# A graph network's first layer: wide edge attributes summed by TensorE in VectorE's place

### What is the reference?

```python
def _L1_gnn_ref(x, edge_index, edge_attr, We, be, W1, b1, W2, b2):   # edge_attr: 50000 x 128
    src, dst = edge_index
    edge_agg = segment_sum(edge_attr @ We + be, dst)                 # the sum the change touches
    x_comb = concatenate([x, edge_agg], axis=-1)
    ...

def _L0_gnn_ref(x, edge_index, W, att_src, att_dst, ...):            # same phase of the kernel
    h = einsum('nd,hdf->nhf', x, W)
    alpha = leaky_relu(a_src[src] + a_dst[dst], 0.2)
    ...                                                              # softmax over a node's edges
    out = segment_sum(h[src] * alpha[:, :, None], dst) + bias
```

### What was edited?

PE sums a tile's masked attributes itself. For each slot, the 128 x 128 block of attributes is loaded as the stationary operand and the identity streams through it; all slots accumulate in PSUM, where the sum stands transposed, as the old PE transpose left it. The reduce on DVE, its two buffers and the transpose are gone.

```diff
-            def gather_sum(t):
-
-                for j, i in enumerate(TILE_PARTS[t]):
-                    n = PARTS[i][2]
-                    ve.wait_ge(s_msk, i + 1)
-                    if j == 0 and t >= 2:
-                        ve.wait_ge(s_at, t - 1)
-                    to = part[:, :] if j else agg[:, t % 2, :]
-                    m = nc.vector.tensor_reduce(to, attr[:, pat[i] * D:(pat[i] + n) * D].rearrange("p (s d) -> p d s", d=D),
-                                                AX.X, ALU.add)
-                    if j:
-                        link(m)
-                        m = nc.vector.tensor_tensor(agg[:, t % 2, :], agg[:, t % 2, :], part[:, :], ALU.add)
-                    m.then_inc(s_agg, 1)
-                    ve.wait_ge(s_agg, i + 1)
...
                     soften(t - 1)
-                    gather_sum(t - 1)
...
             def edges(t):
-                ac.wait_ge(s_at, t + 1)
+                ac.wait_ge(s_agg, TILE_PARTS[t][-1] + 1)
                 nc.scalar.copy(aggT[:, t % 2, :], pa[:, 0:P]).then_inc(s_ac, 1)
...
             def edges(t):
-                pe.wait_ge(s_agg, TILE_PARTS[t][-1] + 1)
+
                 if t:
                     pe.wait_ge(s_ae, t)
-                nc.tensor.transpose(pa[:, 0:P], agg[:, t % 2, :], K.ident[:, :]).then_inc(s_at, 1)
+                for j, i in enumerate(TILE_PARTS[t]):
+                    n = PARTS[i][2]
+                    pe.wait_ge(s_msk, i + 1)
+                    for k in range(n):
+                        m = nc.tensor.matmul(pa[:, 0:P], attr[:, (pat[i] + k) * D:(pat[i] + k + 1) * D], K.ident[:, :],
+                                             start=j == k == 0, stop=i == TILE_PARTS[t][-1] and k == n - 1,
+                                             skip_group_check=True)
+                    m.then_inc(s_agg, 1)
                 pe.wait_ge(s_ac, t + 1)
                 nc.tensor.matmul(pa[:, P:2 * P], aggT[:, t % 2, :], K.wew[:, :], start=True, stop=True,
                                  skip_group_check=True).then_inc(s_am, 1)
```

More of the change, by code:

```diff
@@ L652, in attention_layer @@
     s_acc, s_o, s_sq, s_st = B.sem("weighted_summed"), B.sem("output_ready"), B.sem("squared"), B.sem("sums_taken")
-    s_at, s_ac, s_am, s_ae = B.sem("agg_transposed"), B.sem("agg_copied"), B.sem("edge_projected"), B.sem("edge_kept")
+    s_ac, s_am, s_ae = B.sem("agg_copied"), B.sem("edge_projected"), B.sem("edge_kept")
     s_sh = B.sem("shift_summed")
@@ L671, in attention_layer @@
         G = B.sb("rows", [P, ROOM, D + 4], F32, ph)
-        agg = B.sb("agg", [P, 2, D], F32, ph)
-        part = B.sb("agg_part", [P, D], F32, ph)
         aggT = B.sb("aggT", [P, 2, P], F32, ph)
```

### Where does the old version spend its time?

How to read it: one execution, slowest core, us unless ns; L and a number is a source line. 1 busy time by engine, 2 the same in 40 slices (tenths; PEclk the granted TensorE clock), 3 DMA queues, 4 the chain that set the end, 5 groups by cost and what they waited for, 6 DMA issues and landing times. The chain is left out here.

```text
span 3793.1 us, 24229 instructions
## 1 busy us (share of the span) xinstructions
PE 1824.7 (48%) x6762; PEld 1051.9 (28%) x6763; DVE 2091.2 (55%) x4245; ACT 589.9 (16%) x1506; POOL 2522.3 (66%) x2660
## 2 busy tenths in 40 slices
PE   0245524552110114776776775875442454554653
PEld 0223312332000002443553443543221232221221
DVE  6657736765321334775886775886664676111111
ACT  0112213222000001221332221321000001000000
POOL 0267756761777776777774777774777574777776
PEclk9856656665555556887887887886665666676776
DMA  3343334331223221223221223222335332223221
GB/s 98 116 112 106 104 56 119 110 92 47 56 56 54 55 56 47 56 55 52 55 57 39 58 59 52 59 60 63 107 104 107 85 108 60 53 53 50 55 53 44
DMA packets 137561, 268.18 MB, mean 71 GB/s; under 512 B 50792, under 2 KB 82691, under 8 KB 135242
## 3 DMA queue, kind: packets, MB, share of 16 engines
q0 software_dynamic: 96096, 235.86, 26.1%
q1 hardware_dynamic: 40362, 20.09, 2.0%
q10 hardware_dynamic: 960, 10.60, 0.7%
HBM read 243.41 MB, written 22.95 MB: 70 GB/s over the span
## 5 line engine op out<-in xcount | busy, mean ns | idle before, releaser
L1314 POOL DMA_INDIRECT rows<-convolution_rows,sources x850 | 815.3, 959 | 310.0 <-issue 257.8
L156 POOL DMA_INDIRECT rows<-second_rows,sources x425 | 401.1, 944 | 213.1 <-issue 129.2
L156 POOL DMA_INDIRECT rows<-attention_rows,sources x425 | 402.7, 948 | 187.0 <-issue 128.6
L156 POOL DMA_INDIRECT rows<-last_rows,sources x425 | 401.2, 944 | 170.8 <-issue 129.2
L740 POOL DMA_INDIRECT rows<-first_rows,source_rows x425 | 403.3, 949 | 156.8 <-issue 128.0
L1814 DVE TENSOR_TENSOR rows<-rows,edge_weights 128x1024 f32<-128x1024 f32 (+6 forms) x65 | 66.7, 1026 | 443.8 <-DMA rows<-last_rows,sources 439.3
L1340 PE MATMUL node<-one_over_count,messages 128*128 128x128 f32 x1700 | 275.4, 339 | 54.9 <-ACT messages L1398 54.9
L1327 PE MATMUL message<-conv_edge_w,meta_T 128*128 128x512 f32 (+3 forms) x468 | 260.0, 641 | 86.7 <-DVE messages L1467 79.9
L1174 DVE TENSOR_REDUCE acc<-rows 128x128 f32<-128x1792 f32 (+15 forms) x25 | 94.8, 3792 | 359.4 <-DMA rows<-second_rows,sources 359.4
L1340 PEld LDWEIGHTS node<-one_over_count,messages 128*128 128x128 f32 x1700 | 271.4, 254 | 75.8 <-ACT messages L1398 71.2
L1785 PE MATMUL edge_weights<-L_edge_w,meta_T 128*128 128x512 f32 (+3 forms) x234 | 164.4, 842 | 235.9 <-DVE rows L1814 232.9
(11 more groups left out here) (389 smaller groups left out, 3591.2 us busy)
## 6 DMA issues: line engine op xcount, KB each, us to landing
rows<-convolution_rows,sources POOLq DMA_INDIRECT x850, 2.5
rows<-first_rows,source_rows POOLq DMA_INDIRECT x425, 2.6
rows<-second_rows,sources POOLq DMA_INDIRECT x425, 2.5
rows<-attention_rows,sources POOLq DMA_INDIRECT x425, 2.8
rows<-last_rows,sources POOLq DMA_INDIRECT x425, 2.5
edge_records<-records ACTq DMA_DIRECT2D x1, 6240.0 KB, 16.2
convolution_rows<-new_rows SPq DMA_DIRECT2D x50, 64.0 KB, 1.6
attention_rows<-new_rows SPq DMA_DIRECT2D x25, 128.0 KB, 1.7
```

Source lines behind the costliest of these rows:

```text
L156: nc.gpsimd.indirect_dma_start(out=G[:, at[t] + f - OFF[t], 0:width], out_offset=None, in_=table, in_offset=bass.IndirectOffsetOnAxis(ap=K ...
L1314: nc.gpsimd.indirect_dma_start(out=G[:, uat[u] + k, :], out_offset=None, in_=K.tb[i], in_offset=bass.IndirectOffsetOnAxis(ap=K.idx[:, f0 + ...
```

### How fast was the old version?

| what | value |
|---|---|
| median of 3 runs | 3793.95 us (3790.48 to 3794.61) |
| profiled execution: its own time, its span | 3794.69 us, 3793.1 us |
| busy over the span: PE, DVE, ACT, POOL | 1824.7, 2091.2, 589.9, 2522.3 us |
| stretch 231 to 505 us (tiles 0 to 11): PE, DVE, ACT, POOL busy; granted clock | 148.75, 187.04, 74.32, 193.00 us; 0.62 |
| stretch 505 to 597 us (the tile of 41 slots) | 16.50, 23.70, 13.81, 56.60 us; 0.56 |
| stretch 597 to 866 us (tiles 13 to 24) | 149.12, 188.40, 72.81, 183.18 us; 0.65 |

### What happened to the run time?

Run time went up by 2.1%.

The changed kernel took 3872.16 us (3869.01 to 3873.32) against 3792.48 us (3790.48 to 3794.61) of the kernel before: a ratio of 1.0208, 95% interval 1.0193 to 1.0222, 79.7 us slower. The profiled execution took 3873.15 us, its span is 3871.5 us, 78.4 us longer than before.

A forecast was written before the change was run, and what follows sets the result against it. The prediction took a loop through DVE and PE to pace the first layer's tiles. Products of 106 to 115 us, with -7, -6 and -20 us, were summed to about +80 us: 3874 us, range 3835 to 3908.

The forecast's parts named there:

- The reduce hides beside PE, so its loss brings nothing: First layer's tile loop: removing DVE's 4.04 us reduce lengthens its 2.03 us wait for the spread without shortening the loop.
- The products count in full: First layer's tile loop: 425 f32 products on PE, after the row sums and before the next spread, add their whole time.
- 0.25 to 0.27 us a product, 106 to 115 us: New PE products in the first layer: cost each and for all 425, with the clock mostly risen by then.
- -7 us for the transposes, -6 us behind the gathers of the 41 slots: PE in the first layer: 25 transposes go, -7 us; 24 products hide before the 41-slot tile, -6 us.
- The load behind the 41 slots waits about 10 us longer, beside the loop: Attribute load behind the 41-slot tile: about 10 us more waiting, adding nothing to the loop.
- The raised clock shortens the row sums by about 1 us a tile, -20 us: PE's row sums in the first layer: more PE work lifts the mean clock a little, about 1 us a tile, -20 us.
- The rival named in advance: Clock stays high through the whole first-layer loop, returning 80 to 90 us: about 3795 us; within 0.2% had chance 0.04.

### Why was the prediction right, and which term was off?

The kernel became slower by 79.7 us (ratio 1.0208, interval 1.0193 to 1.0222); 3874 us had been forecast, and 3872.16 us came. The main cause is PE's order: the 425 new products stand between a tile's row sums and the spread of the next source ids, the small bf16 products for which DVE waits. That is inside the loop of DVE and PE that paces the first layer, and the DVE reduce that they replace was not in that loop. With only the products added to the old kernel, the reduce and everything else left as it was, the time rose by 77.7 us, nearly all of the change. With the same products moved ahead of the row sums, where PE waits for DVE, and DVE's addition of the edge product moved ahead of its weighting, the kernel took 3782.5 us, 9.7 us less than the old one.

Point by point:

- *The reduce hides beside PE, so its loss brings nothing.* Right. DVE was ready 2.03 us ahead of the spread in spite of a 4.04 us reduce. With the reduce gone and 52 of 425 products left, the kernel took 9.0 us more, and not some 90 us less.
- *The products count in full.* Right. In the trace DVE's waits for the spread grew from 112.5 to 287.8 us, and the 18 products of one tile moved the spread 3.86 us further from the last weighted row (11.39 us against 7.53 us).
- *0.25 to 0.27 us a product, 106 to 115 us.* Slightly high: 99.7 us, 0.235 us each. The rows of a later layer that it was taken from (2.72 us for 11, 0.25 us each) were the right ones, since here the products follow long row sums and find the high clock.
- *-7 us for the transposes, -6 us behind the gathers of the 41 slots.* Right: 7.3 us, and DVE's wait there fell from 53.4 to 47.6 us.
- *The load behind the 41 slots waits about 10 us longer, beside the loop.* The wait was right: GpSimd's longest wait for the sum grew from 12.8 to 25.0 us. It stays a side matter in this change, as the added products give 77.7 us with the old release. But the release made late by itself costs the old kernel 7.1 us (ratio 1.0017, interval 1.0007 to 1.0026), so it isn't wholly beside the loop.
- *The raised clock shortens the row sums by about 1 us a tile, -20 us.* This step failed. (25 tiles at 1 us would also be 25 and not 20.) The mean granted clock did rise (0.63 to 0.68 in the first twelve tiles), but the row sums of 512 columns took 149.7 us where they had taken 150.0 us. The clock was high in the products themselves, which stand behind the row sums, and for a while after. It fell before the next row sums: between tiles 8 and 9 the products end at 443.4 us, the weight loads of the small products go from 0.13 to 0.25 us each between 449.8 and 452.5 us, and the row sums start at 461.37 us. In tile 9 the weight loads between the row sums come 0.86 us apart at first and 0.43 us apart at the end, the two levels of 1.2 and 2.4 GHz. The mean rose because the new work ran at the high level, and the old work hardly gained.

What stood in place of that -20 us is smaller pieces, read from the traces and not isolated by a run. The products were 99.7 us and not about 110. The other small products and row sums got about 3 us shorter in all. And PE's waits for ACT's copies outside the tile of 41 slots went from 6.4 us to nothing (64.2 us in four waits, 57.8 us of them at that tile, became one wait of 52.1 us at that tile). ACT also waited less for late attribute loads (92.6 us before, 65.6 us after); that the slower loop gave the loads more time is an argument, not shown. 99.7 - 7.3 - 5.8 - 3 - 6.4 is 77 us, against 74.8 us by which the phase ends later; the last 3.6 us of the profiled spans' difference lie behind the phase and were not followed up. So it is partly luck that the forecast came within 2 us: its terms add up to 73 to 82 us only with a gain of 20 us that did not come, and products some 11 us cheaper than forecast, with some 9 us of small gains that nobody forecast, took its place.

The rival named in advance was a clock held high through the whole loop, with a time of about 3795 us. It failed on the same step: the clock fell while PE worked on the short pieces of `places`, the look-up of source positions, and the row sums began at the low level.

In words of the Trainium skill: its page PSUM — Partial Sum Buffer, section "Engine vs sequencer instructions", says that TensorE's matmuls start and complete in program order. This case's traces agree: the spread of tile 10, whose inputs were ready at 434.9 us (the last DVE operation on them starts at 434.71 us and takes 0.18 us), started at 444.07 us, behind 4.18 us of products that nothing in it needs. The page TensorE: Matmul & The Clock Gate, section "What's actually happening", says that the throttled clock is the default and activity releases it. The two orders agree: with the row sums first they took 901 ns a record (the trace has two for each f32 product) and the products behind them 276 ns; with the products first these took 365 ns and the row sums behind them 598 ns.

### What carries over to other kernels?

Before moving work from one engine to another, find which engine's order closes the loop: time taken from an engine that waits anyway brings nothing, and the same time put ahead of an instruction others wait for counted here in full. On an in-order engine the question is less whether it has idle time than where its idle time stands. Put moved work into that wait. Here a change of order turned +80 us into -10 us with the same products. And a mean clock that rises does not say which work gained: look at the level in the rows of the work that should get shorter.

### What did the runs show of the hardware?

Work put ahead of a burst paid for the clock's rise in the burst's place. With the products ahead of the row sums, they took 365 ns a record (two to each f32 product) in the mean in place of 276 ns, and the row sums behind them 598 ns in place of 901 ns: +54.0 us on the products, -56.9 us on the row sums of 512 columns. The mean granted clock of the phase rose to 0.71. In sum nothing was lost by filling the idle time with slow products, which I had not expected to balance so nearly.

An f32 product of 128x128 with a new stationary operand took 0.235 us in this place, whether the operand was a constant or a block that ACT had just masked: 4.18 us for 18 of them in both kernels, 99.7 us for all 425 with the masked blocks and 99.0 us with the constant.
